# Attention product right behind the scores, extra products last in each TensorE step

### What is the reference?

```python
q = (x @ Wq).reshape(h, n, d)
k = (x @ Wk).reshape(h, n, d)
v = (x @ Wv).reshape(h, n, d)
a = jnp.einsum('hnd,hmd->hnm', q, k) * scale
a = a + spatial_encoding + edge_encoding
mask = spatial_encoding == 0.0
a = jnp.where(mask, -1000000.0, a)
a = jax.nn.softmax(a, axis=-1)
a = jnp.where(mask, 0.0, a)
out = jnp.einsum('hnm,hmd->hnd', a, v)
out = out.transpose(1, 0, 2).reshape(n, h * d)
return out @ Wout
...
x = _layernorm(x + _L1_gnn_ref(x, adj, adj, ...), axis=-1)
```

### What was edited?

The extra products of a step go behind the attention product of the same step. Those of kind "count" (in the first head alone) already did from step 11 on.

```diff
             for step in range(STEPS):
                 if step < PAIRS:
                     scores(step)
-                late = [i for i in extras(step) if i[0] == "count" and step >= LAG]
-                for item in extras(step):
-                    if item not in late:
-                        extra_product(item)
+
                 if step >= LAG:
                     attend(step - LAG)
-                for item in late:
+                for item in extras(step):
                     extra_product(item)
```

### What did one profiled run look like?

The page is one execution under the profiler, slowest core; times in us unless marked ns, Lnnn a source line. Parts: engine busy times, 40 slices in busy tenths (PEclk is TensorE's granted clock), DMA queues, the critical chain, the costliest instruction groups (busy, mean ns, idle before and its releaser), DMA issues.

```text
span 2137.3 us, 37678 instructions
## 1 busy us (share of the span) xinstructions
PE 2079.1 (97%) x14625; PEld 1938.0 (91%) x14625; DVE 1897.7 (89%) x2521; ACT 1010.3 (47%) x1432; POOL 705.6 (33%) x665
## 2 busy tenths in 40 slices
PE   7999978999999999999999999999999999999997
PEld 7999967888999999999999999999999999999987
DVE  6999979999889898989889888988898889898998
ACT  4788843333443444444444444444444444444345
POOL 0444567656321332134212522143214321332101
PEclk9999999999999999999999999999999999999999
DMA  5545345444323333333233333333323323332220
GB/s 170 184 154 171 123 161 194 163 151 160 114 92 97 113 119 94 101 107 124 91 99 102 125 102 100 99 120 105 102 92 120 112 93 104 109 119 90 90 89 30
DMA packets 98899, 250.43 MB, mean 117 GB/s; under 512 B 12296, under 2 KB 50960, under 8 KB 97328
## 3 DMA queue, kind: packets, MB, share of 16 engines
q1 hardware_dynamic: 78496, 180.42, 25.8%
q0 software_dynamic: 20240, 67.78, 9.7%
HBM read 210.39 MB, written 37.77 MB: 116 GB/s over the span
## 4 chain that ended last, share of the span: by engine, by line
PE 74%; DVE 7%; issue 3%; DMA 1%; ACT 0%; POOL 0%; DVEq 0%; SPq 0%; POOLq 0%
PE l_acc L1224 10%; PE l_acc L1226 10%; PE l_acc L1225 10%; PE l_score L1169 10%; PE l_score L1170 10%; PE l_score L1171 10%; PE l_extra L1171 5%; PE l_extra L1170 5%; PE l_extra L1169 5%; DVE l_pt_lo L1390 1%; DVE l_ring L1459 1%; DVE l_ring L1522 1%; DVE l_run L1472 1%; DVE xt L1522 1%; DMA bias_scratch<-bias_t 0%
## 5 line engine op out<-in xcount | busy, mean ns | idle before, releaser
L1224 PE MATMUL l_acc<-l_vp_hi,l_pt_hi 128*128 128x258 f32 x1984 | 561.0, 283 | 6.6 <-DVE l_pt_lo L1390 3.5
L1226 PE MATMUL l_acc<-l_vp_hi,l_pt_lo 128*128 128x258 f32 x1984 | 558.5, 281 | 0.0
L1225 PE MATMUL l_acc<-l_vp_lo,l_pt_hi 128*128 128x256 f32 x1984 | 557.6, 281 | 0.0
L1086 POOL TENSOR_TENSOR l_w_lo<-w_raw,l_w_hi 128x512 fp32r<-128x512 f32 x182 | 283.2, 1556 | 813.0 <-ACT l_w_hi L1270 811.8
L1290 ACT ACTIVATE l_ring<-l_ring 128x1024 f32<-128x1024 f32 x163 | 173.0, 1061 | 536.3 <-DVE l_ring L1522 536.3
L1224 PEld LDWEIGHTS l_acc<-l_vp_hi,l_pt_hi 128*128 128x128 f32 x1984 | 374.3, 189 | 11.6 <-DVE l_pt_lo L1390 4.9
L1225 PEld LDWEIGHTS l_acc<-l_vp_lo,l_pt_hi 128*128 128x128 f32 x1984 | 375.8, 189 | 2.9
L1226 PEld LDWEIGHTS l_acc<-l_vp_hi,l_pt_lo 128*128 128x128 f32 x1984 | 374.6, 189 | 0.0
L1290 ACT ACTIVATE xt<-xt 128x1024 f32<-128x1024 f32 x91 | 96.6, 1061 | 322.0 <-DVE xt L1522 322.0
L1522 DVE TENSOR_TENSOR l_ring<-l_ring,l_shift 128x1024 f32<-128x1024 f32 x163 | 221.6, 1360 | 0.6
L1390 DVE TENSOR_TENSOR l_pt_lo<-l_ring,l_pt_hi 128x1024 fp32r<-128x1024 f32 x165 | 207.3, 1256 | 1.1 <-ACT l_pt_hi L1306 0.5
(11 more groups left out here) (261 smaller groups left out, 4970.7 us busy)
## 6 DMA issues: line engine op xcount, KB each, us to landing
l_bias_t<-bias_scratch SPq DMA_DIRECT2D x149, 512.0 KB, 3.3
bias_t<-bias_scratch SPq DMA_DIRECT2D x75, 512.0 KB, 3.3
adj_n<-in_adj_dram SPq DMA_DIRECT2D x8, 2048.0 KB, 8.9
at_scratch<-l_raw SPq DMA_DIRECT2D x64, 256.0 KB, 2.3
w_raw<-in_L_gnn_Wv_dram POOLq DMA_DIRECT2D x64, 256.0 KB, 3.3
w_raw<-in_L_gnn_Wq_dram POOLq DMA_DIRECT2D x60, 256.0 KB, 3.3
w_raw<-in_L_gnn_Wk_dram POOLq DMA_DIRECT2D x56, 256.0 KB, 3.3
l_bias_t<-at_scratch SPq DMA_DIRECT2D x42, 256.0 KB, 3.0
```

The lines of the kernel that those rows point to most:

```text
L1086: nc.gpsimd.tensor_tensor(lo, w_raw[w % 2][:], hi.bitcast(f32), ALU.subtract).then_inc(w_lo_pool, 1)
L1224: nc.tensor.matmul(o[:, 0:VW], pt_hi[p % 2][:, rc, rows], v_hi, start=first, stop=False)
L1225: nc.tensor.matmul(o[:, 0:D], pt_hi[p % 2][:, rc, rows], v_lo, start=False, stop=False)
L1226: return nc.tensor.matmul(o[:, 0:VW], pt_lo[p % 2][:, rc, rows], v_hi, start=False, stop=end)
```

### How fast was the old version?

| what | value |
|---|---|
| median of 3 runs | 2142.03 us (2141.75 to 2142.25) |
| the profiled execution's own time | 2139.1 us |
| its span | 2137.3 us |
| PE busy | 2079.1 us (97%) |
| DVE busy | 1897.7 us (89%) |
| ACT busy | 1010.3 us (47%) |
| POOL (GpSimd) busy | 705.6 us (33%) |
| share of the chain that ended last: PE, DVE | 74%, 7% |

### What was predicted before the run?

TensorE was taken to bound the second layer. Takings (22 x 0.9 + 8 x 0.2 = 21 us) and steps without extra products (3 us) add to about 2,142 us: 2,166 us, range 2,146 to 2,188 us.

### What happened to the run time?

Slower: a run takes 1.4% more time than it did.

| | before | after |
|---|---|---|
| median of 4 runs each | 2141.89 us (2141.24 to 2142.25) | 2171.78 us (2170.45 to 2172.9) |
| span of the profiled execution | 2137.3 us | 2168.6 us |
| PE busy | 2079.1 us | 2088.9 us |
| DVE busy | 1897.7 us | 1944.2 us |
| share of the chain that ended last: PE, DVE | 74%, 7% | 60%, 16% |

The kernel is slower by 1.44% (ratio 1.0144, 95% interval 1.0132 to 1.0156), 29.9 us. The granted clock is the same in both profiles (0.996), and so is the number of instructions (37,678).

A forecast was written before the change was run, and what follows sets the result against it.

The forecast's parts named there:

- TensorE bounds the kernel: Second layer: TensorE sets the pace; its attention products waited only 6.6 us in 1,984 uses.
- nothing is to be won: Second layer: the change removes no TensorE work, only moves who waits for whom; faster by over 0.2% given 0.04.
- The taking's place in its step: Once in eight steps: VectorE's chain ends at 3.6 us, scores at 2.73 us, so TensorE stands for 0.9 us.
- The fourth taking of a head: The one unit of a head without an extra product in the step before: perhaps 0.2 us lost, eight times.
- The steps without extra products: There VectorE's other deadlines lose a few tenths, 3 us in all.
- strongest way to an unchanged time: VectorE and ScalarE run ahead, hiding the taking behind the scores: about 2,142 us; chance of within 0.2%: 0.13.
- first term: Takings with an extra product in the step before, two missing at the ends: 22 x 0.9 us.

### Why was the prediction right, and what it sized too small?

Forecast were 2,166 us, that is 24 us more than before; 2171.78 us were measured, 29.9 us more. Main cause, as measured: TensorE waits at the takings. In the change, VectorE reads out a finished unit's accumulators (the taking, once in eight steps) only behind the split (into a high and a low part) of an extra product that now ends one attention product (2.88 us) later, while the attention product that needs the accumulators free asks for them 1.43 us earlier or more. TensorE's wait for the taking rose from 3.1 to 21.9 us, and in heads 2 to 8 the steps with a taking lost 22.3 of the 31.3 us by which the profiled execution grew. When only the split came late (extra products last in the steps ahead of a taking alone), the kernel took 2140.09 us against 2140.75 us; when only the attention product was moved up in the steps of a taking, 2148.17 us; with both, 2164.67 us against 2141.56 us; and with the whole change but the taking put ahead of the split on VectorE, 2150.9 us instead of 2171.78 us.

- That TensorE bounds the kernel and that nothing is to be won held. No step became shorter by more than 0.03 us in heads 2 to 7.
- The taking's place in its step was forecast to end at about 3.6 us, hand-overs included, against scores of 2.73 us, so that TensorE stands for 0.9 us. In the trace the four instructions end 3.50 us into the step, the attention product starts at 3.65 us, and these steps lost 0.93 to 0.96 us each. In heads 2 to 8 there are 20 of them, 18.8 us in all; 22 x 0.9 = 19.8 us had been set for the whole kernel. One place counted too many is the last taking of the last head: no extra product lies in that step or the one before, and it lost nothing. The one such place of the first head lost 2.6 us beside the work on the masks.
- The fourth taking of a head, with no split ahead, was set at 0.2 us and lost 0.49 us (1.6 us set in all, 3.5 us measured in heads 2 to 8 and 1.4 us in the first). This term was sized too small. The taking ended 2.94 us into that step already before the change, behind the 2.73 us of the scores, so with the attention product moved up alone it lost 0.39 us: here the earlier start is enough. The other 0.10 us came from GpSimd, as in the next point: with its split of the weights held back, this step took 7.47 instead of 7.57 us. The trace of before shows the 2.94 us; the estimate did not draw on it.
- The steps without extra products were put at 3 us in all, "a few tenths" of lateness on VectorE. They lost 6.9 us in heads 2 to 8. This term was mis-sized: it allowed for VectorE's work coming later, and not for one of its instructions taking longer. The late split of the extra product put VectorE's subtraction and GpSimd's split of the next weights on the same moment, since both wait for casts of ScalarE behind that product. The subtraction then lasted 2.33 us instead of 1.72 us before the change, the bias came late, and in the run of steps without extra products, where VectorE has no slack, the steps grew by 0.35 and 0.11 us. With GpSimd's split held back until the subtraction was done, it lasted 1.22 us and these waits were gone from heads 2 to 7. The 0.9 us in the last head are another matter: they stayed with the split of the weights held back, GpSimd splits no weights there, and their cause was not tested.
- The forecast's strongest way to an unchanged time, a taking hidden behind the scores, did not come: VectorE and ScalarE were not ahead, because both waited for the extra product itself (1.30 us of idle on VectorE in front of the split in step 3 of the fifth head).

With the taking ahead of the split on VectorE and GpSimd's split of the weights held back from the second head on, the kernel took 2144.16 us against 2141.56 us before. The sum of 24 us was thus right in its first term and, against the 29.9 us measured, 6 us short, in the fourth takings and in the steps without extra products.

### What carries over to other kernels?

When work is moved later on the engine that bounds, look at the in-order lists of the engines that consume it: an instruction that they must finish for something else may stand behind the wait that has just become longer. Ask for each deadline both how much later the supplier gets and how much earlier the consumer asks; here the later supplier alone cost nothing, the earlier consumer alone 7 us, and both together 23 us. And a shift in time also changes which instructions of VectorE and GpSimd meet.

### What did the runs show of the hardware?

A stall of TensorE cost more here than its idle time in the list. In step 3 of the fifth head (steps counted from 0), the attention product after the wait has 0.73 us of idle in front of it, and the step was 0.95 us longer. The matmul before it, listed with 0.39 us, would have been followed after about 0.23 us in an unbroken row, and the first one after the stall held TensorE for 0.19 us instead of 0.12 us. In heads 2 to 8 the listed waits for the taking grew from 0.3 to 16.6 us, and the steps with a taking by 22.3 us.

VectorE and GpSimd held each other up when both worked on two inputs in SBUF. An example lies between steps 14 and 15 of the fifth head. In the kernel before, VectorE (DVE):

```profile
1315.92 1.22 DVE L1390 TENSOR_TENSOR l_pt_lo<-l_ring,l_pt_hi 128x1024 fp32r<-128x1024 f32 x1
1317.05 0.68 DVE L1432 SCALAR_TENSOR_TENSOR qt_lo<-l_extra,qt_hi 128x512 fp32r<-128x512 f32 x1
1317.65 1.72 DVE L1522 TENSOR_TENSOR l_ring<-l_ring,l_shift 128x1024 f32<-128x1024 f32 x1
```

and GpSimd (POOL):

```profile
1316.14 2.15 POOL L1086 TENSOR_TENSOR l_w_lo<-w_raw,l_w_hi 128x512 fp32r<-128x512 f32 x1 [3.59 <-ACT l_w_hi L1270]
```

GpSimd's instruction begins 0.22 us after a VectorE one and lasts 2.15 us; VectorE's subtraction begins before it ends and ends 1.08 us behind it (1319.37 against 1318.29). In the changed kernel the two are:

```profile
1335.70 2.33 DVE L1519 TENSOR_TENSOR l_ring<-l_ring,l_shift 128x1024 f32<-128x1024 f32 x1
1335.66 1.29 POOL L1086 TENSOR_TENSOR l_w_lo<-w_raw,l_w_hi 128x512 fp32r<-128x512 f32 x1 [4.42 <-ACT l_w_hi L1267]
```

GpSimd begins first, by 0.04 us, and lasts 1.29 us, and the subtraction again ends 1.08 us behind it (1338.03 against 1336.95). In both kernels the one that begins second seems to do nothing until the first is done. The Trainium skill says so in "SBUF — State Buffer", section "SBUF: two separate sides": VectorE and GpSimd share a pair of ports, and of a VectorE instruction with two inputs in SBUF and a GpSimd one that reads SBUF, whichever starts first holds it for its whole length while the other stands. This case's traces agree: 2.33 us is about the 1.25 us left of GpSimd's instruction and 1.08 us of work. They agree on the exception too, a VectorE instruction with one input in SBUF alone: the addition of the bias, whose other input is in PSUM, lasts 1.23 us while GpSimd's split runs beside it (from 1336.15 and from 1335.95 us, with GpSimd's split held back until the subtraction was done). The total over the kernel shifted in the same way: GpSimd's splits of the weights fell from 283.2 to 244.6 us, and the larger group of subtractions rose from 221.6 to 253.7 us.
